# Two normalisations in a two-layer graph kernel: one without its shift, the other's shift in two one-operand instructions

## What was changed

GpSimd's second normalisation takes the mean and rstd as its two per-partition scalars, `(r - mean) * rstd`, in place of rstd and the shift, `r * rstd + shift`, and so waits for the reciprocal only. VectorE's second shift is computed for the last batch alone, for ScalarE's half. The first shift is computed half by half: two instructions with one tensor operand of one element per partition and a per-partition scalar, in place of one instruction that multiplies two tensors of two elements per partition.

```diff
-            act.wait_ge(shift2_ready, B)
+            act.wait_ge(shift2_ready, 1)
...
-                nc.vector.scalar_tensor_tensor(shift1[b.slot][:], mv1[b.slot][:, :, 0], -1.0, rstd1[b.slot][:],
-                                               ALU.mult, ALU.mult).then_inc(shift1_ready, 1)
+                for t in range(T):
+                    last = nc.vector.tensor_scalar(shift1[b.slot][:, t:t + 1], mv1[b.slot][:, t, 0:1],
+                                                   rstd1[b.slot][:, t:t + 1], -1.0, ALU.mult, ALU.mult)
+                last.then_inc(shift1_ready, 1)
...
-            def shift_2(b):
-                dve.wait_ge(rstd2_ready, b.b + 1)
+            def shift_2_of_last():
+                b = batch(B - 1)
+                dve.wait_ge(rstd2_ready, B)
                 nc.vector.scalar_tensor_tensor(shift2[b.slot][:], mv2[b.slot][:, :, 0], -1.0, rstd2[b.slot][:],
                                                ALU.mult, ALU.mult).then_inc(shift2_ready, 1)
...
                 g_lo(b1)
-                if b4:
-                    shift_2(b4)
                 scale_and_shift_1(b0)
...
             scale_2(batch(B - 2))
             variance_2(batch(B - 1))
-            shift_2(batch(B - 2))
             scale_2(batch(B - 1))
-            shift_2(batch(B - 1))
+            shift_2_of_last()
...
             def await_layernorm_2(b):
-                pool.wait_ge(shift2_ready, b.b + 1)
+                pool.wait_ge(rstd2_ready, b.b + 1)
...
-                    nc.gpsimd.tensor_scalar(x2[b.slot][:, t], r2[b.slot][:, t], rstd2[b.slot][:, t:t + 1],
-                                            shift2[b.slot][:, t:t + 1], ALU.mult, ALU.add).then_inc(x2_halves, 1)
+                    nc.gpsimd.tensor_scalar(x2[b.slot][:, t], r2[b.slot][:, t], mv2[b.slot][:, t, 0:1],
+                                            rstd2[b.slot][:, t:t + 1], ALU.subtract, ALU.mult).then_inc(x2_halves, 1)
```

More of the change, by code:

```diff
@@ L766, in _ @@
             scale_2(batch(B - 4))
-            shift_2(batch(B - 4))
             dve.wait_ge(st2_halves, 2 * (B - 3) + 2)
@@ L785, in _ @@
             pick_sums(batch(B - 1))
-            shift_2(batch(B - 3))
             statistics_2_half(batch(B - 2), 0)
```

## What the kernel has to compute

```python
def _layernorm(x, axis=-1, eps=1e-05):
    m = jnp.mean(x, axis=axis, keepdims=True)
    v = jnp.var(x, axis=axis, keepdims=True)
    return (x - m) / jnp.sqrt(v + eps)

# layer 0
y = jnp.einsum('nm,bmd->bnd', adj, x)
out = jnp.einsum('bnd,do->bno', y, weight) + bias
x = _layernorm(x + out, axis=-1)
# layer 1
q = jnp.einsum('bnd,ed->bne', x, Wq)
k = jnp.einsum('bnd,ed->bne', x, Wk)
v = jnp.einsum('bnd,ed->bne', x, Wv)
rel = jnp.einsum('bnd,bmd->bnm', q, k)
rel = adj.T[None, :, :] * rel
rel = rel / jnp.linalg.norm(rel, axis=2, keepdims=True)
x = _layernorm(x + jnp.einsum('bnm,bmd->bnd', rel, v), axis=-1)
```

## The kernel as it stood

| what | us |
|---|---|
| median of 3 runs | 326.13 (325.89 to 326.72) |
| profiled execution, its own time | 325.53 |
| its span | 323.7 |
| TensorE busy | 310.2 (96%) |
| VectorE busy | 259.5 (80%) |
| GpSimd busy | 203.4 (63%) |
| ScalarE busy | 198.3 (61%) |
| last stores, 128 KB each, issue to landing: SyncE's, ScalarE's | 2.4, 2.3 |

### Profiler output for the unedited kernel

How to read it: one execution, slowest core, us unless ns; L and a number is a source line. 1 busy time by engine, 2 the same in 40 slices (tenths; PEclk the granted TensorE clock), 3 DMA queues, 4 the chain that set the end, 5 groups by cost and what they waited for, 6 DMA issues and landing times. The chain is left out here.

```text
span 323.7 us, 8008 instructions
## 1 busy us (share of the span) xinstructions
PE 310.2 (96%) x2533; PEld 306.4 (95%) x2533; DVE 259.5 (80%) x813; ACT 198.3 (61%) x425; POOL 203.4 (63%) x226
## 2 busy tenths in 40 slices
PE   8699999999999999999999999999999999999990
PEld 7699999999999999999999999999999999999980
DVE  2476878888987787798778779977877998788795
ACT  3466566666576666666666666766666676665741
POOL 3616556667667666775676677567667766665542
PEclk9799999999999999999999999999999999999997
DMA  6500102110121210111121101112110111200003
GB/s 152 204 34 0 35 3 65 67 34 34 65 67 66 68 65 32 33 65 65 65 65 65 39 25 65 65 65 65 65 52 27 51 65 65 65 34 32 34 20 110
DMA packets 10576, 18.56 MB, mean 57 GB/s; under 512 B 1152, under 2 KB 2176, under 8 KB 10560
## 3 DMA queue, kind: packets, MB, share of 16 engines
q1 hardware_dynamic: 10192, 17.83, 16.2%
q0 software_dynamic: 80, 0.26, 0.8%
q10 hardware_dynamic: 288, 0.26, 0.2%
HBM read 9.96 MB, written 8.39 MB: 57 GB/s over the span
## 5 line engine op out<-in xcount | busy, mean ns | idle before, releaser
L812 POOL TENSOR_TENSOR x_l<-x_in,x_h 128x512 fp32r<-128x512 f32 x32 | 41.7, 1302 | 76.1 <-ACT x_h L416 76.1
L640 DVE CUSTOM_DVE_ANT_0 ssq_diag<-ps_ssq,ident 128x128 f32<-128x128 f32 x64 | 16.0, 288 | 39.6 <-PE ps_ssq L311 39.6
L818 POOL TENSOR_TENSOR xb<-x_in,bias_in 128x512 f32<-128x512 f32 x32 | 41.3, 1290 | 8.5 <-DMA bias_in<-in_L_gnn_bias_dram 3.8
L436 ACT ACTIVATE x<-r,shift,rstd 128x256 f32<-128x256 f32 x64 | 35.0, 595 | 18.5 <-DVE shift L607 17.5
L835 POOL TENSOR_TENSOR s_l<-s,s_h 128x512 fp32r<-128x512 f32 x31 | 40.3, 1299 | 9.2 <-ACT s_h L463 7.0
L828 POOL TENSOR_SCALAR x<-r,rstd,shift 128x256 f32<-128x256 f32 x62 | 34.7, 569 | 6.2 <-DVE shift L677 6.1
L451 ACT CAST gT_h<-ps_g 128x512 fp32r<-128x512 f32 x32 | 18.8, 587 | 30.2 <-PE ps_g L232 30.2
L463 ACT CAST s_h<-s 128x512 fp32r<-128x512 f32 x32 | 19.9, 621 | 26.0 <-DVE s L634 26.0
L849 POOL TENSOR_TENSOR fold_l<-fold,fold_h 128x256 fp32r<-128x256 f32 x31 | 22.9, 737 | 16.1 <-ACT fold_h L476 16.1
L422 ACT CAST yT_h<-ps_y 128x512 fp32r<-128x512 f32 x32 | 18.7, 585 | 20.7 <-PE ps_y L232 20.5
L224 PE MATMUL ps_rel<-gT_h,x1T_h 128*128 128x256 f32 x128 | 28.2, 302 | 0.0
(11 more groups left out here) (106 smaller groups left out, 1019.8 us busy)
## 6 DMA issues: line engine op xcount, KB each, us to landing
x_in<-in_x_dram SPq DMA_DIRECT2D x32, 256.0 KB, 2.6
out_dram<-x SPq DMA_DIRECT2D x31, 256.0 KB, 2.0
w_in<-in_L_gnn_weight_dram SPq DMA_DIRECT2D x1, 256.0 KB, 3.4
bias_in<-in_L_gnn_bias_dram POOLq DMA_DIRECT2D x1, 256.0 KB, 8.4
wv_in<-in_L_gnn_Wv_dram SPq DMA_DIRECT2D x1, 256.0 KB, 8.6
wq_in<-in_L_gnn_Wq_dram SPq DMA_DIRECT2D x1, 256.0 KB, 8.1
wk_in<-in_L_gnn_Wk_dram SPq DMA_DIRECT2D x1, 256.0 KB, 9.0
adj_in<-in_adj_dram ACTq DMA_DIRECT2D x1, 128.0 KB, 2.4
```

The costliest lines, as they stand in the source:

```text
L436: last = nc.scalar.activation(x1[b.slot][:, t], r[b.slot][:, t], ACT.Identity, bias=shift1[b.slot][:, t:t + 1], scale=rstd1[b.slot][:, t:t ...
L812: nc.gpsimd.tensor_tensor(x_l[b.slot][:], x_in[b.slot][:], x_h[b.slot][:].bitcast(F32), ALU.subtract).then_inc(x_l_ready, 1)
L818: nc.gpsimd.tensor_tensor(xb[b.slot][:], x_in[b.slot][:], bias_in[:], ALU.add).then_inc(xb_ready, 1)
```

## Expected

The prediction took TensorE to bound the steady part, so savings on VectorE and GpSimd there counted 0 us; only the end gained, 326.13 - 0.2 = 325.9 us, with a range from 325.3 to 326.6.

## On the chip

The kernel now needs 0.73% less time.

The changed kernel takes 324.26 us in the median of 8 runs (323.63 to 325.73), the kernel before, run beside it, 326.51 us (325.89 to 328.37). The ratio is 0.9927 with a 95% interval from 0.9903 to 0.9951: 1.6 to 3.2 us faster. The forecast was 325.9 us with a range from 325.3 to 326.6, and a chance of 0.07 for a gain of this size.

What follows compares the result with a forecast made beforehand.

Steps and rivals of the forecast that it cites:

- TensorE is busy 99.96 of 100 us and hardly ever waits, so nothing that shortens VectorE's work there can move the end: Steady part: bound by TensorE, VectorE about 84% busy; shortening VectorE's or GpSimd's work there gains 0 us.
- An earlier first normalisation in the batches with a long shift only adds to slack that TensorE doesn't use: Steady part, batches with first shifts up to 1.282 us: first normalisation starts earlier, worth 0 us.
- way to slower: First shift: both new instructions stand as long as the old; 13 x 0.88 = 11 us, 337 us; slower by over 0.3%: 0.06.
- A first shift with one tensor operand and scalars should not stand beside GpSimd: VectorE's first shift: the pair of instructions doesn't stand while GpSimd holds something; some 0.2 to 0.3 us.
- The second shifts, 0.400 us in the median, are about 12 us of VectorE: VectorE: all 32 second shifts but one go, about 12 us in all, slack worth 0 us.
- On GpSimd the normalisation keeps its form and its 0.557 us: GpSimd's second normalisation: its form is kept, so its time should stay at 0.557 us.
- Without the second shift to wait for, 0.1 to 0.2 us come off at the end: Kernel's end: GpSimd and SyncE's last store about 0.2 us sooner, then ScalarE's store holds; 0.1 to 0.2 us off.

## Looking back

### Why the prediction was wrong

The main cause of the gain: before, in 13 of 32 batches, VectorE's first shift (two elements per partition, two operand tensors in SBUF) started 0.03 us after GpSimd had begun its 1.3 us addition of the bias, and stood until that ended: 1.28 us in place of 0.16. That made the first normalisation late, and TensorE's transposition of it with it, by 0.15 to 0.2 us each time. In the changed kernel the first shift starts 0.15 to 0.24 us ahead of the addition from batch 4 to batch 30, takes 0.34 us in its two instructions, and no transposition is late. From TensorE's first sum of squares to its last matmul the kernel took 282.35 us before and 279.84 us after: 2.5 us. The slower normalisation gave 0.8 us back at the end (8.16 to 8.99 us), so these two parts account for 1.7 us, within the measured 1.6 to 3.2 us. (The trace of the changed kernel also reaches that first sum 0.38 us later.)

- **TensorE is busy 99.96 of 100 us and hardly ever waits, so nothing that shortens VectorE's work there can move the end: this is the step that failed.** It put the steady part at 0 us, and the steady part was worth 2.5 us. The busy time of matmuls covers gaps of 0.2 us: one alone has a duration of about 0.28 us in the trace, while they start every 0.12 us. The column of weight loads, beside it in the same windows, had 74.28 of 75 us and 99.13 of 100 us: 0.7 and 0.9 us idle. After the change it is full. The Trainium skill, "Perfetto Trace Analysis", section "Identifying the Most-Contended Engine", says that matmul busy time is a poor measure of how near TensorE is to its limit, and that the busy share of weight loads is one to use. The two traces agree: in 100 us that column moved by 0.87 us, and that of the matmuls by 0.04.
- **An earlier first normalisation in the batches with a long shift only adds to slack that TensorE doesn't use: failed with it.** Where the first shift was short there was slack: the normalisation ended at 276.49, the transposition's load began at 277.49. Where the shift was long they stood at 286.92 and 287.04, with no slack. The prediction named the long shifts and priced a way to slower with "no slack left ahead of the transposition" in just those batches; the same reasoning, that a long shift eats the slack of 1 us, pointed to the gain.
- **A first shift with one tensor operand and scalars should not stand beside GpSimd: right.** The pair took 0.33 to 0.34 us in all, a little over the 0.2 to 0.3 us that I had put. The changed kernel can't test it against the addition, as the pair begins ahead of it. With the first shift alone split in two, and all second shifts kept, the pair started 0.03 us behind the addition in the same 13 batches, its longest instruction was 0.216 us, and the kernel took 324.12 us (ratio 0.9913, 0.9885 to 0.9941). The Trainium skill, "SBUF — State Buffer", section "Who interferes with whom", has VectorE instructions with two SBUF inputs contend with GpSimd instructions that read SBUF; it calls the port pair that they share an exclusive lock and says that issue order decides who blocks. The shift from 284.51 to 285.79 beside the addition from 284.48 to 285.78 agrees with it.
- **Which part did it: either.** With only the second normalisation changed and the first shift left as one instruction, the kernel took 325.19 us (ratio 0.9931, 0.9903 to 0.996): with no second shift of 0.4 us ahead of it, the first shift started before the addition in every batch from 4 to 30. With VectorE's work untouched and GpSimd adding the bias after the normalisation, it took 325.29 us (ratio 0.9949, 0.9929 to 0.9968), and the late transpositions were gone as well. In all of these TensorE's part, from the first sum to its last matmul, was 279.8 to 279.9 us. By the traces the first shift alone in two is the better part, as the end of the kernel stays at 8.22 us with it, against 8.91 us with the second normalisation alone; the medians and intervals of the runs leave that open. I had expected the second normalisation alone to be slower than the kernel before by 0.9 to 1.3%, with the shift behind the addition in nearly every batch, and that was wrong.
- **The second shifts, 0.400 us in the median, are about 12 us of VectorE: right as a duration, but most of it is standing.** The second shift also has two operand tensors. In 28 batches it started during GpSimd's subtraction (128x256, 0.74 us) and ended 0.01 to 0.03 us behind it, as at 284.01 to 284.41 beside 283.65 to 284.39. In the last four batches it met no such subtraction and took 0.13 to 0.16 us.
- **On GpSimd the normalisation keeps its form and its 0.557 us: wrong.** Its two operations changed from multiply and add to subtract and multiply. Subtract and multiply took 1.226 us a half. With multiply and add on the same two scalars it was 0.556 us, so it is the pair of operations, not where the mean lies.
- **Without the second shift to wait for, 0.1 to 0.2 us come off at the end: wrong for that reason alone.** SyncE's last store went from 5.38 us behind TensorE's last matmul to 6.50. With multiply and add it was 5.04, which is 0.34 us less than before: GpSimd's last normalisation started 0.23 us sooner, about what I had put, and its two halves took 1.09 us in place of 1.20. The pair of operations then cost 1.46 us.
- **The way to slower, 337 us by two new instructions that each stand as long as the one did**, did not come: the longest took 0.215 us.

What stays open: why GpSimd starts the addition 0.07 or 0.08 us behind the second shift's end where the steps are written out and in the third step of each turn of the loop, and 0.22 to 0.24 us behind it in the other two, which is what lets the first shift start ahead there.

### What to carry to other kernels

Before calling an engine saturated, look for gaps in the starts of an instruction that it does once a step: 9.46 to 9.52 us among steps of 9.31 us was the whole gain here. Where a tiny instruction's maximum is far above its median (1.282 against 0.170 us), read the slack of what follows in those batches and not in a typical one; the remedy may be one operand tensor in place of two, or another order on the other engine. And an equivalent form of an elementwise operation on GpSimd is not of equal cost until measured, which matters where it is followed by the last store.

### What the runs showed of the hardware

- A VectorE instruction with two operand tensors in SBUF on 128x2 took 1.27 or 1.28 us where it started 0.03 us behind GpSimd's addition on 128x512, and ended within 0.02 us of the addition's end; away from it, 0.16 us. Beside GpSimd's subtraction of two tensors on 128x256 the same kind of instruction ended 0.01 to 0.03 us behind it, in 28 of 28 batches. The same product as a tensor of one element per partition with a scalar of one element per partition took 0.21 us beside the same addition.
- It did not stand behind GpSimd's instruction with one tensor and two scalars. In the last microseconds of the kernel before, the shift took 0.16 us in the middle of it:
```profile
319.32 1.20 POOL L828 TENSOR_SCALAR x<-r,rstd,shift 128x256 f32<-128x256 f32 x2 [1.68 <-DVE shift L677]
...
319.73 0.16 DVE L677 SCALAR_TENSOR_TENSOR shift<-mv,rstd 128x2 f32<-128x2 f32 x1
```
  GpSimd's two halves took 1.20 us there and 1.09 us at 316.55, with no shift beside them. For the last batch, at 303.43, the first shift started 0.01 us behind such a pair and took 0.18 us; the pair took 1.09 us. The Trainium skill, "SBUF — State Buffer", section "Who interferes with whom", speaks of any GpSimd instruction that reads SBUF; on these rows the measurement decides, and the shift was not blocked.
- GpSimd's 128x256 float32 instruction with two per-partition scalars takes 0.557 us as multiply and add, and 1.226 us as subtract and multiply.
